# Gated cross-attention: scores with the keys stationary, and the softmax taken across partitions

**Profile.** One profiled execution on the slowest core, in us unless ns is written; L12 is line 12 of the kernel. 1 busy time (PEld: TensorE's weight loads), 2 busy tenths in 40 slices (PEclk: granted clock), 3 DMA queues, 4 the chain that ended last, 5 costly groups with the idle time before them and its releaser, 6 DMA issues.

```text
span 2020.1 us, 33215 instructions
## 1 busy us (share of the span) xinstructions
PE 1991.4 (99%) x12948; PEld 1802.9 (89%) x12948; DVE 1019.3 (50%) x1652; ACT 876.6 (43%) x1597; POOL 322.2 (16%) x104
## 2 busy tenths in 40 slices
PE   7999999999999999999999999999999999999988
PEld 6899999998989999999999998999999999998765
DVE  2145455546464555545554646455544555464445
ACT  4444444444444454435443444435443444344332
POOL 3201010020202020202102020202020101102442
PEclk9999999999999999999999999999999999999978
DMA  4601001010101010102301010101010100103300
GB/s 162 209 21 42 20 13 48 8 53 0 61 0 61 0 61 0 51 26 93 142 12 51 0 61 0 61 0 61 0 41 20 41 20 10 63 1 111 119 31 18
DMA packets 17008, 90.45 MB, mean 45 GB/s; under 512 B 2426, under 2 KB 2426, under 8 KB 14404
## 3 DMA queue, kind: packets, MB, share of 16 engines
q1 hardware_dynamic: 16964, 89.83, 12.9%
HBM read 81.56 MB, written 8.26 MB: 44 GB/s over the span
## 4 chain that ended last, share of the span: by engine, by line
PE 94%; DMA 2%; DVE 2%; POOL 1%; ACT 1%; issue 0%; POOLq 0%; DVEq 0%; ACTq 0%
PE banks L819 25%; PE banks L820 24%; PE banks L821 24%; PE banks L917 8%; PE banks L901 8%; PE banks L916 4%; DMA stage<-wq 1%; POOL cx_lo L363 1%; POOL wv_lo L363 0%; DVE v_lo L660 0%; PE banks L919 0%; ACT v_hi L422 0%; ACT cx_hi L422 0%; DMA stage<-ctx 0%; POOL wk_lo L363 0%
## 5 line engine op out<-in xcount | busy, mean ns | idle before, releaser
L363 POOL TENSOR_TENSOR cx_lo<-stage,cx_hi 128x1000 fp32r<-128x1000 f32 (+2 forms) x73 | 263.1, 3616 | 1506.8 <-ACT cx_hi L422 1506.8
L820 PE MATMUL banks<-wv_lo,cx_hi 128*125 128x256 f32 x1536 | 432.2, 281 | 0.0
L821 PE MATMUL banks<-wv_hi,cx_lo 128*125 128x256 f32 x1536 | 431.2, 281 | 0.0
L819 PE MATMUL banks<-wv_hi,cx_hi 128*125 128x256 f32 x1536 | 430.5, 280 | 0.3 <-DVE v_lo L617 0.3
L819 PE MATMUL banks<-cx_hi,wk_hi 128*128 128x250 f32 (+2 forms) x1088 | 372.6, 342 | 0.1
L821 PE MATMUL banks<-cx_hi,wk_lo 128*128 128x250 f32 (+2 forms) x1088 | 367.5, 338 | 0.0
L820 PE MATMUL banks<-cx_lo,wk_hi 128*128 128x250 f32 (+2 forms) x1088 | 366.2, 337 | 0.0
L617 DVE TENSOR_TENSOR v_lo<-banks,v_hi 125x256 fp32r<-125x256 f32 x384 | 162.7, 424 | 359.0 <-ACT v_hi L427 358.8
L472 ACT ACTIVATE p_sb<-banks,negmax 112x1500 f32<-112x1500 f32 x128 | 194.0, 1516 | 224.7 <-DVE negmax L680 224.7
L819 PEld LDWEIGHTS banks<-wv_hi,cx_hi 128*125 128x125 f32 x1536 | 285.4, 186 | 1.1 <-DVE v_lo L617 0.5
L427 ACT ACTIVATE v_hi<-banks 125x256 fp32r<-125x256 f32 x384 | 146.9, 383 | 321.3 <-PE banks L821 318.1
(11 more groups left out here) (128 smaller groups left out, 2617.0 us busy)
## 6 DMA issues: line engine op xcount, KB each, us to landing
stage<-ctx SPq DMA_DIRECT2D x32, 1000.0 KB
stage<-ctx SPq DMA_DIRECT2D x32, 500.0 KB
stage<-wq SPq DMA_DIRECT2D x8, 1024.0 KB
stage<-wo SPq DMA_DIRECT2D x8, 1024.0 KB
q_dram<-qo SPq DMA_DIRECT2D x4, 896.0 KB, 7.2
o_dram<-qo SPq DMA_DIRECT2D x4, 896.0 KB, 3.8
qo<-q_dram SPq DMA_DIRECT2D x4, 896.0 KB, 4.4
qo<-o_dram SPq DMA_DIRECT2D x4, 896.0 KB, 5.7
```

The source lines that it names most:

```text
L363: nc.gpsimd.tensor_tensor(lo, stage[0:rows, slot, 0:width], hi.bitcast(F32), ALU.subtract).then_inc(split_done, 1)
L819: nc.tensor.matmul(dst, ah, bh, start=first, stop=False)
L820: nc.tensor.matmul(dst, ah, bl, start=False, stop=False)
L821: return nc.tensor.matmul(dst, al, bh, start=False, stop=last)
```

**Timings so far.**

| what the page of the profile says | value |
|---|---|
| measured times | 2010.79, 2011.8, 2022.23 us |
| span of the profiled execution | 2020.1 us |
| TensorE matmul busy (PE) | 1991.4 us, 99% |
| weight loads busy (PEld) | 1802.9 us, 89% |
| VectorE, ScalarE, GpSimd busy (DVE, ACT, POOL) | 50%, 43%, 16% |
| chain of waits: PE, DMA, DVE, POOL, ACT | 94%, 2%, 2%, 1%, 1% |

**Reference program.**

```python
q = (layernorm(x) @ wq).reshape(b, 56, 32, 128) / sqrt(128)
k = repeat((ctx @ wk).reshape(b, 1500, 8, 128), 4, axis=2)
v = repeat((ctx @ wv).reshape(b, 1500, 8, 128), 4, axis=2)
scores = einsum('bqhd,bkhd->bhqk', q, k)
probs = softmax(scores, axis=-1)
out = einsum('bhqk,bkhd->bqhd', probs, v).reshape(b, 56, 4096) @ wo
x = x + tanh(g_xattn) * out
x = x + tanh(g_ffn) * ffn(layernorm(x))
```

**Patch.** The scores are now products with the keys stationary, so that 125 keys stand on the partitions and 224 query rows (four heads) along them, 12 chunks in six banks. VectorE takes a maximum over the chunks, four small matmuls with an identity turn it (`turn_max`), VectorE takes the rest of the maximum (`neg_max`), and four more spread it over the partitions (`spread_max`). VectorE subtracts it, ScalarE takes the exponential and rounds it, GpSimd makes the remainder. The row sum goes over the chunks on VectorE and over the partitions with two matmuls by ones, and the division is done on the output. The weighting of a step now stands behind the scores of the next step. Keys are made in three pieces of 500 instead of four of 250 and 500, and the context is loaded in six parts instead of four. The removed lines are those of the kernel above and are left out here, as are the constants, the semaphores and the loads.

```diff
+            def probs_lo(s):
+                for j in range(KUSES):
+                    pool.wait_ge(p_hi_done, s * KUSES + (j + 1))
+                    c = slice(j * CPK, (j + 1) * CPK)
+                    nc.gpsimd.tensor_tensor(pt_lo[0:CH, c, :], p3[0:CH, c, :], pt_hi[0:CH, c, :].bitcast(F32),
+                                            ALU.subtract).then_inc(p_lo_done, 1)
+            def sums_lo(s):
+                pool.wait_ge(rs_hi_done, s + 1)
+                nc.gpsimd.tensor_tensor(rs_lo[0:CH, :], rs[0:CH, :], rs_hi[0:CH, :].bitcast(F32),
+                                        ALU.subtract).then_inc(rs_lo_done, 1)
...
+            def take_shift(s):
+                act.wait_ge(shift_full, s + 1)
+                nc.scalar.activation(shift[0:CH, :].rearrange("p (h t) -> p h t", h=REP),
+                                     banks[0:CH, 0:REP, SPARE:SPARE + TQ], copy).then_inc(shift_ready, 1)
+            def exp_use(s, j):
+                act.wait_ge(sub_done, s * KUSES + (j + 1))
+                c = slice(j * CPK, (j + 1) * CPK)
+                nc.scalar.activation(p3[0:CH, c, :], p3[0:CH, c, :], ACT.Exp).then_inc(exp_done, 1)
+            def probs_hi(s, j):
+                act.wait_ge(exp_done, s * KUSES + (j + 1))
+                c = slice(j * CPK, (j + 1) * CPK)
+                nc.scalar.activation(pt_hi[0:CH, c, :], p3[0:CH, c, :], copy).then_inc(p_hi_done, 1)
+            def sums_hi(s):
+                act.wait_ge(rs_ready, s + 1)
+                nc.scalar.activation(rs_hi[0:CH, :], rs[0:CH, :], copy).then_inc(rs_hi_done, 1)
...
             def body(it, g, b, then):
                 for p in range(PAIRS):
+                    s = it * PAIRS + p
+                    last = then == LAST and p == 3
+                    if p < 3:
+                        split_q(b, p + 1, g == 1)
+                    elif then == NEXT_BATCH:
+                        split_q(b + 1, 0, g == 1)
+                    elif then == NEXT_GROUP:
+                        split_q(0, 0, True)
+                    take_shift(s)
+                    if not last:
+                        k_hi_use(s + 1, 0)
+                    exp_use(s, 0)
+                    if not last:
+                        k_hi_use(s + 1, 1)
+                    exp_use(s, 1)
+                    probs_hi(s, 0)
+                    if not last:
+                        k_hi_use(s + 1, 2)
+                    exp_use(s, 2)
+                    probs_hi(s, 1)
+                    probs_hi(s, 2)
+                    if p % 2 == 1:
+                        sums_hi(s)
+                        continue
+                    if p == 2 and then == NEXT_GROUP:
+                        hi_part(L_SWITCH, W4, wk_hi[:, :])
+                    for c in range(NCH):
+                        v_hi_use(it * 2 + p // 2, c)
+                        if c == 2:
+                            sums_hi(s)
+                        if p == 0 or c % CPP != CPP - 1:
+                            continue
+                        q = c // CPP
                         if then == NEXT_BATCH:
+                            hi_part(L_LOOP[g] + q, NF * PW, part(cx_hi, q), later=b * PARTS // 2)
                         elif then == NEXT_GROUP:
+                            hi_part(L_SWITCH + 1 + q, NF * PW, part(cx_hi, q))
+                        elif q in (2, 5):
+                            hi_part(L_WO + q // 3, W4, wo_hi[q // 3])
+                    if p == 2 and then == NEXT_GROUP:
+                        hi_part(L_SWITCH + 1 + PARTS, W4, wv_hi[:, :])
...
+            def max_use(s):
+                dve.wait_ge(s_full, s + 1)
+                nc.vector.tensor_reduce(mx[0:CH, :], score.rearrange("p j c r -> p r j c"), AX.XY,
+                                        ALU.max).then_inc(max_ready, 1)
+            def neg_max(s):
+                dve.wait_ge(maxt_full, s + 1)
+                nc.vector.tensor_reduce(
+                    negmax[0:RH, :],
+                    banks[0:RH, 0:4, SPARE:SPARE + PIECE].rearrange("p (h i) n -> p h i n", h=2),
+                    AX.XY, ALU.max, negate=True).then_inc(negmax_ready, 1)
+            def subtract(s, j):
+                if j == 0:
+                    dve.wait_ge(shift_ready, s + 1)
+                for_chunks = shift[0:CH, :].unsqueeze(1).unsqueeze(1).to_broadcast([CH, CPK // BANKC, BANKC, R])
+                nc.vector.tensor_tensor(
+                    p3[0:CH, j * CPK:(j + 1) * CPK, :].rearrange("p (j c) r -> p j c r", c=BANKC),
+                    score[:, j * CPK // BANKC:(j + 1) * CPK // BANKC, :, :], for_chunks,
+                    ALU.add).then_inc(sub_done, 1)
+            def row_sum(s):
+                dve.wait_ge(exp_done, s * KUSES + KUSES)
+                nc.vector.tensor_reduce(rs[0:CH, :], p3[0:CH, :, :].rearrange("p c r -> p r c"), AX.X,
+                                        ALU.add).then_inc(rs_ready, 1)
+            def out_use(s, b, p):
+                dve.wait_ge(w_full, s + 1)
+                nc.vector.reciprocal(rinv[:, :], banks[:, W_BANK, R:2 * R]).then_inc(rinv_ready, 1)
+                dve.wait_ge(rinv_ready, s + 1)
                 nc.vector.tensor_tensor(qo3[:, p * REP:(p + 1) * REP, bass.ts(b, TQ)],
+                                        banks[:, W_BANK, 0:R].rearrange("p (h t) -> p h t", h=REP),
+                                        rinv[:, :].rearrange("p (h t) -> p h t", h=REP),
+                                        ALU.mult).then_inc(w_done, 1)
...
             def body(it, g, b, then):
                 for p in range(PAIRS):
+                    s = it * PAIRS + p
+                    last = then == LAST and p == 3
+                    neg_max(s)
+                    for j in range(KUSES):
+                        subtract(s, j)
+                        if not last:
+                            k_lo_use(s + 1, j)
+                    row_sum(s)
+                    if p % 2 == 0:
+                        for c in range(NCH):
+                            v_lo_use(it * 2 + p // 2, c)
+                    if not last:
+                        max_use(s + 1)
+                    out_use(s, b, p)
+            for q in range(KUSES):
+                k_lo_use(0, q)
+            max_use(0)
...
+            def k_use(s, p, q, between=None):
+                if q == 2:
+                    pe.wait_ge(k_done, s * KUSES + 1)
                 c = slice(p * D, (p + 1) * D)
+                dst = banks[:, K_BANKS[q], 0:KW].rearrange("p (q t) -> p q t", t=PW)
+                two = slice(q * KW // PW, (q + 1) * KW // PW)
                 for f in range(NF):
+                    if f == 2 and between is not None:
+                        between()
+                    ins = three(dst, wkh[:, f, c], wkl[:, f, c], cxh[:, two, f, :], cxl[:, two, f, :],
                                 f == 0, f == NF - 1)
+                ins.then_inc(k_full, 1)
+            def v_use(v0, i2, c, s):
+                v = v0 + i2
                 if c == 0:
+                    pe.wait_ge(sub_done, s * KUSES + 2)
                 elif c == 2:
+                    pe.wait_ge(sub_done, s * KUSES + 3)
                 elif c >= 4:
+                    pe.wait_ge(v_done, v * NCH + (c - 3))
+                i = slice(c % CPP * CH, (c % CPP + 1) * CH)
+                n = slice(i2 * VW, (i2 + 1) * VW)
                 dst = banks[0:CH, V_BANKS[c % 4], 0:VW]
                 for f in range(NF):
+                    ins = three(dst, cxh[:, c // CPP, f, i], cxl[:, c // CPP, f, i], wvh[:, f, n], wvl[:, f, n],
+                                f == 0, f == NF - 1)
+                ins.then_inc(v_full, 1)
+            def scores(s, p, freed, values):
+                pe.wait_ge(qs_ready, s + 1)
+                r = slice(p * R, (p + 1) * R)
+                for c in range(NCH):
+                    j = c // BANKC
+                    if c % CPK == 0:
+                        pe.wait_ge(k_done, s * KUSES + (c // CPK + 1))
+                    if freed is not None and c % CPK == 0:
+                        pe.wait_ge(sub_done, freed * KUSES + (c // CPK + 1))
+                    if values is not None and c % BANKC == 0 and j in V_BANKS:
+                        pe.wait_ge(v_done, values * NCH + (NCH - len(V_BANKS) + V_BANKS.index(j) + 1))
+                    k = slice(c * CH, (c + 1) * CH)
+                    ins = three(banks[0:CH, j, c % BANKC * R:(c % BANKC + 1) * R], k_hi[:, k], k_lo[:, k],
+                                qs_hi[:, r], qs_lo[:, r], True, True)
+                ins.then_inc(s_full, 1)
+            def turn_max(s):
+                pe.wait_ge(max_ready, s + 1)
                 for h in range(2):
+                    for i in range(2):
+                        at = i * (CH - PIECE)
+                        ins = nc.tensor.matmul(banks[0:RH, 2 * h + i, SPARE:SPARE + PIECE],
+                                               mx[0:CH, h * RH:(h + 1) * RH], ident_r[0:CH, at:at + PIECE],
```

(244 more changed lines are left out.)

225 lines of the change are left out of this document (33 added, 192 removed).

**Predicted.** TensorE, busy 99% of the span, was taken to bound the kernel: 134 us less work over 64 steps, minus waits of 26 us (GpSimd) and 19 us (VectorE), saves about 89 us, giving 1923 us, range 1868 to 1985.

**After the run.** Change in run time: +8.1%.

The changed kernel takes 2178.49 us, against 2016.8 us for the kernel before in the runs beside it (four of each): the ratio is 1.081, with a 95% interval of 1.078 to 1.084. It was forecast faster and is slower.

A forecast was written before the change was run, and what follows sets the result against it.

The forecast's parts named there:

- the saving that was forecast: Whole kernel: about 89 us saved, which gives 1923 us.
- The first maximum over the chunks: VectorE: maximum over 2,688 numbers costs 3.1 us at 1.15 ns per number and hides behind 4.0 us of weighting.
- the sum of likely terms: Whole kernel: 134 us less TensorE work, with 26 us and 19 us coming back as waits; about 89 us saved.
- The reciprocal and the product behind it: VectorE, before the second maximum: perhaps 0.3 us of waiting in each of 64 steps, 19 us.
- TensorE's saving: TensorE, step without values: 18.6 us falls to 16.5 us, 2.1 us less; over 64 steps 134 us less.
- the eight small products: TensorE, each step: eight small products add about 0.5 us, an estimate.
- GpSimd's remainders: 32 steps without values: three remainders, 2.1 us each, end about 0.8 us after TensorE wants them, 26 us.
- The way to the other side: VectorE: strided maxima and sums at half rate, 6.2 us each; waits of 237 us, about 2115 us; slower by over 1% 0.08.

**Why the prediction was wrong.**

The main cause: the change gave VectorE two slow operations in a queue that runs in order, ahead of results that TensorE needs next. They are the row sum over chunks that lie 896 bytes apart in SBUF (5.19 us in each of 64 steps) and the reciprocal of 224 columns (1.56 us). With the sum read in the order of memory (2.95 us) the kernel took 2107 us instead of 2178; with a copy (0.39 us) for the reciprocal it took 2128 us. Both are measures of a cost and not remedies, since the one sums other elements and the other leaves the division out. The second cause: TensorE's instructions were loaded anew in six turns of the first loop; with 64 instructions of padding, which only move the loop and change no result, it took 2137 us. With all three it took 2005 us, beside 2014 us for the kernel before. So these three account for the whole loss against the kernel before, but not for the saving that was forecast: 2005 us is still 82 us above 1923, and outside the range that ended at 1985.

- The step that failed is the one on VectorE. The first maximum over the chunks was priced, at 3.1 us, and measured 2.96 us, and it was said to hide behind 4.0 us of weighting. Its length does; its start does not, since the row sum stands before it in the same queue, and the sum of likely terms had no term for the row sum at all. In the step at 1363 us the sum ran until 1368.3 us and the maximum until 1371.2 us, when TensorE had been idle for 1.15 us; in steps with values the sum also held back the first remainders of the values, for 1.4 us.
- The reciprocal and the product behind it were put at 0.3 us of waiting in a step, without a row for the reciprocal. The copy in its place shows its worth: 51 us over 64 steps, 0.8 us in each.
- The second step that failed is the size of TensorE's saving. That the time follows what TensorE issues plus its waits was right, and so was the way of the saving. But a step without values was put at 16.5 us, 2.1 us less than before; without the slow operations it takes 17.5 us, 1.2 us less than the 18.7 us measured before. Scores take 3.93 us where 3.8 were counted, weighting with the products by ones 4.54 us where 4.0 were, and the eight small products, with the later start of the products behind them, about 0.9 us where an estimate said 0.5. A turn of four steps takes 106.4 us, against 108.9 us before the change.
- GpSimd's remainders were to cost 26 us, 0.8 us in each of 32 steps. The mechanism was right and the size was not: each takes 2.13 us, as counted, and TensorE's weighting waits for the third, but that costs 0.3 us in a step, about 10 us in all, beside 6.6 us in the last step.
- A wait that nobody counted stays when all three causes are taken away: 37.9 us for the values, where the kernel before has 0.3. In the timeline ScalarE stands for a part of the next context there, 4.31 us in one place, ahead of the values' rounded part. No run changed these loads, so that cause is read and not tested.
- The way to the other side was named, with 0.08 for a slower kernel: sums and maxima read with strides at half rate, for 2115 us. It was half right: the sum from SBUF ran at 1.93 ns per number (5189/2688), the maximum from PSUM, with a stride as long, at 1.10 ns (2957/2688). And 2115 us with the sum and the maximum both slow was still too low, since the reciprocal and the loading of instructions were not in it.
- The loading of instructions was not foreseen: 42 us. At a seam between two turns TensorE stood idle for 6.28 us, and the products behind it ran at half the clock for a while; moved by 64 instructions, the seam shows the 1.14 us of idle time that VectorE's maximum costs there anyway.

What is left open: why the three edits together gave 173 us where their single savings add to 164 (the wait for the second maximum, which grew by 10.8 us when only the sum was mended, is a likely reason, not tested); what the wait for the values that stays would be worth; and the part of the 82 us that neither it nor TensorE's work explains.

**What to carry to other kernels.**

When work moves off TensorE to an engine that looks half idle (VectorE was busy 50% before), price every operation that the change adds to its queue, not only the one on the path: the one ahead of it in the queue sets when it starts. Price a reduction by its access pattern and its memory, count the small products that a new layout needs at the distance between starts that they cause, and an operation with no row in the profile (a reciprocal of 224 columns) as unknown, with a wide range. If an engine stands idle for "issue" at the seam of a loop, look at the packets of the instruction queue in that stretch before looking for a wait. A table of waits leaves out short ones that overlapping products hide; the distance between two starts shows them.

**What the runs showed of the hardware that was not expected.**

- VectorE's sum of 2,688 numbers per partition took 5.19 us with numbers 896 bytes apart in SBUF and 2.95 us in order; the maximum over as many numbers, as far apart or farther in PSUM, took 2.96 us, 1.10 ns per number, beside 1.15 ns for the maximum over neighbouring numbers in PSUM in the kernel before (1720/1500). The Trainium skill, "SBUF — State Buffer", section "Door 1: The DMA port swizzle", says that SBUF has lines of 16 bytes and that an access that crosses to a new line pays a penalty; the two sums agree. For PSUM it speaks of lines of 8 bytes and of slower matmuls; VectorE's reads showed no such penalty here.
- A reciprocal took 1.56 us for 128x224 where a copy of the same data took 0.39 us.
- TensorE's loop was loaded anew in every turn at one place in the code (nine packets in a turn) and not at another, 64 instructions on (none). The Trainium skill, "Runtime: NRT & Kernel Launch", section "Instruction fetch mechanics", says that code comes in blocks of 16 KiB and that a taken branch to a block that is not there stalls the engine; the packets agree (1.41 MB in 86 packets, 16.4 KB each), and so does the idle time of 6.3 us. The same section speaks of a window of two blocks of 256 instructions, and also of room for 2,048 instructions on TensorE; the loops that were not loaded again, with some 1,520 matmuls and weight loads in a turn, show that more than two blocks stay. Why the one place is bad and the other is not, no run here shows.
- After 6.28 us without work the granted clock fell to 0.50 of 2.4 GHz, though TensorE had been busy 4.46 of the 4.50 us before; products of 500 columns then started 0.42 us apart instead of 0.23. In the loop that was moved, with 1.14 us idle at the seam, the clock stayed at 1.00.
